# Order of the last two key quads in a fused two-layer kernel's second attention, and of its last division

## The diff under test

The last two quads of every group change places, and the turn of the last outputs moves ahead by one in the list that TensorE and VectorE both follow at the end.

```diff
         KEY_ORDER = [b for j in range(TT // 2) for b in (j, TT - 1 - j)]
         QUADS = [(j, c) for j in KEY_ORDER for c in range(j * P // BANK, HALVES)]
+        QUADS[-2:] = QUADS[:-3:-1]
         UNITS = [(j, c, h) for j, c in QUADS for h in range(HG)]
...
-        LAST_TURNS = [("X", 0, 0), ("X", 0, 1), ("O", G1 - 1, 1), ("X", 1, 0), ("X", 1, 1)]
+        LAST_TURNS = [("X", 0, 0), ("O", G1 - 1, 1), ("X", 0, 1), ("X", 1, 0), ("X", 1, 1)]
```

## What the kernel has to compute

```python
def _L1_attn_ref(x, w_q, w_k, w_v, w_o):      # x: 1 x 1024 x 256
    q = split_heads(x @ w_q)                  # 16 heads of 16
    k = split_heads(x @ w_k)
    v = split_heads(x @ w_v)
    scores = jnp.einsum('bhqd,bhkd->bhqk', q, k) * scale
    scores = jnp.where(causal, scores, -jnp.inf)
    probs = jax.nn.softmax(scores, axis=-1)
    attn = jnp.einsum('bhqk,bhkd->bhqd', probs, v)
    return attn.reshape(b, s, D_MODEL) @ w_o
...
x = x + _L1_attn_ref(xn, ...) + _L1_ffn_ref(xn, ...)
```

## Where the time went without the edit

| what | before |
|---|---|
| median of 3 runs | 715.48 us |
| lowest to highest | 710.91 to 716.78 us |
| the profiled execution, its own time | 715.46 us |
| its span in the trace | 713.7 us |
| TensorE matmul busy | 674.2 us (94%) |
| VectorE busy | 542.4 us (76%) |
| ScalarE busy | 454.8 us (64%) |
| GpSimd busy | 206.7 us (29%) |
| chain that ended last, TensorE / VectorE / ScalarE | 78% / 10% / 4% |

### Profiler output for the unedited kernel

One profiled execution on the slowest core, in us unless ns is written; L12 is line 12 of the kernel. 1 busy time (PEld: TensorE's weight loads), 2 busy tenths in 40 slices (PEclk: granted clock), 3 DMA queues, 4 the chain that ended last, 5 costly groups with the idle time before them and its releaser, 6 DMA issues.

```text
span 713.7 us, 11635 instructions
## 1 busy us (share of the span) xinstructions
PE 674.2 (94%) x4232; PEld 495.6 (69%) x4232; DVE 542.4 (76%) x948; ACT 454.8 (64%) x909; POOL 206.7 (29%) x233
## 2 busy tenths in 40 slices
PE   7999999999999999999999999998979898999796
PEld 4788888788888888888888888786634443333225
DVE  6588888798987788887889993868577787787303
ACT  2687676787776878766877871647332365666673
POOL 4233121351322233213221126735173411212120
PEclk9999999999999999999999999999998999999999
DMA  5200102100101101100000106206998000000001
GB/s 192 93 1 1 30 17 53 61 2 15 28 4 52 62 1 31 16 16 0 2 16 16 16 17 178 59 1 147 209 204 150 2 1 2 1 3 1 1 1 60
DMA packets 18712, 31.45 MB, mean 44 GB/s; under 512 B 4392, under 2 KB 9512, under 8 KB 18528
## 3 DMA queue, kind: packets, MB, share of 16 engines
q1 hardware_dynamic: 18224, 28.35, 16.4%
q0 software_dynamic: 432, 2.36, 1.6%
HBM read 28.72 MB, written 4.24 MB: 46 GB/s over the span
## 4 chain that ended last, share of the span: by engine, by line
PE 78%; DVE 10%; ACT 4%; issue 3%; POOL 3%; DMA 2%; SPq 1%; POOLq 0%; DVEq 0%; ACTq 0%
PE ps L1494 67%; PE ps L1611 10%; DVE low L1381 3%; POOL xhid L873 2%; ACT pt L1116 1%; DMA qs<-rows 1%; DVE xhid L1439 1%; DVE xn L1163 1%; ACT prob L1008 1%; DVE stats L1145 1%; DVE acc L1305 1%; SPq L731 1%; DMA acc<-x 1%; PE ps L1780 0%; PE ps L1509 0%
## 5 line engine op out<-in xcount | busy, mean ns | idle before, releaser
L1022 ACT ACTIVATE pth<-ps 128x512 fp32r<-128x512 f32 x144 | 84.2, 599 | 53.4 <-PE ps L1611 39.5
L788 POOL CAST oh<-on 128x512 fp32r<-128x512 f32 x32 | 26.2, 818 | 291.9 <-DVE on L1282 184.5
L1381 DVE TENSOR_REDUCE low<-ps 128x1 f32<-128x512 f32 (+3 forms) x192 | 95.8, 550 | 19.1 <-PE ps L1494 18.9
L1266 DVE TENSOR_TENSOR ptl<-ps,pth 128x512 fp32r<-128x512 f32 x144 | 96.7, 684 | 16.0 <-ACT pth L1022 15.6
L1116 ACT ACTIVATE pt<-ps 128x512 f32<-128x512 f32 (+3 forms) x192 | 81.4, 496 | 42.9 <-PE ps L1494 42.1
L1255 DVE TENSOR_REDUCE nmin<-ps 128x1 f32<-128x640 f32 (+6 forms) x88 | 89.8, 1022 | 18.2 <-PE ps L1494 17.5
L1008 ACT ACTIVATE prob<-ps,nmin 128x128 f32<-128x128 f32 (+7 forms) x128 | 94.2, 746 | 12.7 <-DVE nmin L1255 12.5
L1194 DVE COPY_PREDICATED w<-from_on,lut_sb 128x544 f32<-128x544 int16 x120 | 98.5, 857 | 0.1
L981 ACT ACTIVATE from_on<-idxb,below 128x544 bf16<-128x544 bf16 x120 | 85.1, 746 | 0.7 <-DVE w L1194 0.7
L1611 PE MATMUL ps<-ident,prob 128*128 128x128 f32 x576 | 82.0, 273 | 0.0
L1611 PEld LDWEIGHTS ps<-ident,prob 128*128 128x128 f32 x576 | 66.5, 141 | 8.1 <-DVE ptl L1266 0.4
(11 more groups left out here) (220 smaller groups left out, 1529.3 us busy)
## 6 DMA issues: line engine op xcount, KB each, us to landing
rbc<-sums SPq DMA_DIRECT2D x16, 256.0 KB, 3.8
qs<-scratch SPq DMA_DIRECT2D x24, 128.0 KB, 9.7
ks<-scratch SPq DMA_DIRECT2D x24, 128.0 KB, 11.2
wq_st<-wqk SPq DMA_DIRECT2D x4, 640.0 KB, 5.9
idx_st<-idx SPq DMA_DIRECT2D x4, 544.0 KB, 4.5
wo_st<-wo SPq DMA_DIRECT2D x4, 512.0 KB, 3.6
share<-shares SPq DMA_DIRECT2D x4, 512.0 KB, 7.6
acc<-x SPq DMA_DIRECT2D x2, 512.0 KB, 4.5
```

What stands on the lines that cost most here:

```text
L788: pool.tensor_copy(oh[:, u % 2, :], on[:]).then_inc(osplit, 1)
L1022: act.activation(pth[:, b % PT_RING, :], src, ACT.Copy).then_inc(tr_h, 1)
L1266: dve.tensor_tensor(ptl[:, b % PT_RING, :], ps[:, T_BANK + ENTRY_NO[key] % 2, :], f32(pth[:, b % PT_RING, :]), ALU.subtract).then_inc(tr_l, 1)
L1381: dve.tensor_reduce(dst, ps[:, bank:bank + -(-width // BANK), :].rearrange("p b n -> p (b n)")[:, 0:width], AX_X, ALU.min).then_inc(a_min, 1)
```

## On the chip

New time over old: 1.0058, so slower.

| | before | after |
|---|---|---|
| median of 12 runs each | 715.41 us | 719.88 us |
| lowest to highest | 710.91 to 719.11 us | 716.23 to 724.10 us |
| ratio after to before, 95% interval | | 1.0058, 1.0030 to 1.0086 |
| the profiled execution, its own time | 715.46 us | 723.62 us |
| its span in the trace | 713.7 us | 721.9 us |

The kernel became slower by 719.88 - 715.41 = 4.5 us. The profiled pair is 8.2 us apart: its run of after is one of the slower ones, and 1.7 us of the difference lie ahead of the changed part (the first exponential of the second attention starts at 569.28 us before and 570.99 us after, behind instructions that the change does not touch).

The account below looks back on a forecast made before the run. TensorE was taken to set the pace in the second attention. +1.2 us at the three changes of group and about +0.4 us at the end gave +1.6 us at most; +0.8 was taken: 716.2 us, range 712.8 to 718.8.

Parts of the forecast that it names:

- The place of the loss: Changes of group, second attention: quad 10's weighing falls behind the next group's first score, so TensorE stands 1.06 us longer each.
- the price of the order alone: Each of three changes of group: 1.06 us lost, 0.67 us won, net +0.39 us, +1.2 us in all.
- the earlier last one: Changes of group: last weighing at unit 47 instead of 49, so TensorE's 0.67 us wait behind ScalarE's output copy goes.
- The end: After the last group: earlier last weighing against the division now on the first projection's path, net about +0.4 us.
- the last weighing: End of kernel: unmasked it could start about 0.8 us sooner, but back-to-back weighings leave some 0.2 us won.
- the division between the two subtractions: End: the last division, 0.70 us, now stands between the small-part subtractions that the first projection waits for.
- has the same work left: Changes of group: after standing 1.06 us longer behind the minima rows' transfer, TensorE has unchanged work to do.
- the sum of 1.6 us: Changes of group and end together: +1.6 us at most.
- slack elsewhere: Whole kernel: slack such as waits for VectorE swallows part of the +1.6 us, leaving +0.8 us.
- The rival: Changes of group: minima rows land before TensorE arrives, 1.06 us not lost, 712.7 us; faster by over 1%: chance 0.02.
- The 0.8 us that it put for the end: End, in the way to the other side: the unmasked last weighing starts sooner and wins 0.8 us.

## Looking back

### Why the prediction was wrong

The forecast was slower by 0.8 us, at 716.2 us (range 712.8 to 718.8). The time went the forecast way but more than five times as far, to 719.88 us.

**The main cause.** One weighing of 1.06 us (TensorE's product of one quad's exponentials with the values), which had kept TensorE at work ahead of its wait for the transfer of the next group's minima rows, came to stand behind that wait. The wait grew from 4.7 to 6.8 us over the three changes of group, and behind it the granted clock fell to its lower level more often: over the stretches of 13 to 18 us around the three changes it averaged 0.91, 0.81 and 0.88 in the profiled execution, against 1.00, 1.00 and 0.87 before, and five of the six weighings behind the three waits took 1.5 to 1.9 us instead of 1.06. Two runs show it. With that weighing alone moved two units later in the kernel before, from unit 43 to 45 (a unit being one head of a quad), and nothing else, the kernel took 719.51 us against 714.93 beside it. With the change whole and seven idle products, whose result is overwritten, put ahead of the wait, it took 714.44 us instead of 719.88, and in its profiled execution the clock stayed at 1.00 through all three changes of group.

The Trainium skill says in "TensorE: Matmul & The Clock Gate", section "HAM oscillation — how this bites in real kernels", that a wait for a transfer between bursts of matmuls can put the array back to half rate, so that the next burst starts cold. At the second change of group the trace agrees: 0.98 granted from 640 to 642 us, with 0.47 us of work, then 0.50 for the 6 us that followed.

**What held.** The place of the loss was right: ahead of the next group's first score. So, in the main, was the price of the order alone, which was put at +1.06 us for the moved weighing and -0.67 us for the earlier last one, +0.39 us at each change of group and +1.2 us in all. At the first change of group, with the clock at 1.00 in each of the three kernels compared, moving the first weighing alone cost 16.88 - 15.78 = +1.10 us, and the whole change with the wait filled 16.39 - 15.78 = +0.61 us, so the last weighing gave back 0.49 us. At the second, with the clock at 1.00 too, the whole change with the wait filled cost 14.81 - 14.48 = +0.33 us. At the third it cost nothing: with idle products in both, the change took 12.27 us and the kernel before 12.30. That makes 0.9 us of the 1.2. The end was right too: -0.2 us was put for the last weighing and +0.6 us for the division between the two subtractions. The swap alone measured -0.36 us there, the new turns alone +0.64, and both +0.35, against the +0.4 forecast.

**The step that failed** is "has the same work left": the work behind the wait was priced at the durations of before, 1.06 us a weighing, as if the clock could not move. The trace of before already showed that it could move. At its third change of group, behind a wait of 1.90 us, a weighing of the same size took 1.94 us at a granted clock of 0.50; the timeline and the stretch:

```profile
671.28 2.16 PE L1494 MATMUL ps<-qs,ks 99*128 99x512 bf16 x5 [1.90 <-DMA qs<-rows]
673.37 1.94 PE L1494 MATMUL ps<-pt,vg 128*32 128x512 f32 x8
```

```profile
672.00:674.00 2.00, 1.93 (x7) 0.41 (x10) 0.00 (x0) 1.27 (x3) 0.00 (x0) 0.50 0.00 0
```

With the idle products in the kernel before, that third stretch went from 13.46 to 12.30 us. The missed term, taken as the change's stretches less those of the change with the wait filled, is 1.69 + 3.02 + 1.68 = 6.4 us in the profiled execution. Of that the kernel before paid 13.46 - 12.30 = 1.2 us at its third change, so 5.2 us are new in the profiled pair. How the 4.5 us between the medians divide into clock and order was not measured; the profiled execution of the change, at 723.62 us, is one of its longer ones. Taking only half of the sum of 1.6 us for slack elsewhere was a guess and a small part of the error: with the clock up the order costs 0.9 us at the changes and 0.35 us at the end, so it makes about 0.5 us of the 3.7 us by which the forecast fell short.

**The spread fits.** Of the 12 runs of the change, the five with a mean clock of 0.990 took 717.8 us on average, and the seven at 0.981 to 0.988 took 721.6. So a lower clock goes with a longer time. The clock of a run is a mean over the whole kernel, and it can fall elsewhere too. Over all runs of each kernel it averaged 0.985 and 0.987 where the weighing stands behind the bare wait (the quads swapped alone, the change, the weighing moved alone: medians of 719.5 to 719.9 us), 0.989 to 0.990 in the kernel before and with the closing turns alone changed (714.93 to 717.21), and 0.993 to 0.994 with the idle products or with the weighing put ahead of the wait again (711.57 to 714.81).

**The rival.** The way to the other side was that the minima rows land before TensorE gets to them, so that the 1.06 us are not lost. They did not: TensorE waited 2.77, 1.89 and 2.14 us for them. With the change whole but the weighing one unit earlier, ahead of the wait, the kernel took 711.57 us against 715.98 beside it. So the whole change was worth 4.4 us once its moved weighing was kept in front. Part of that is the clock, which stayed at 1.00 at the third change of group, where it had fallen before (11.26 us against 13.46). Part is the order: at the second change, with the clock at 1.00 in both kernels, the stretch took 13.78 us against 14.48, and these 0.70 us are close to the 0.67 us that the prediction had put for the earlier last weighing. The 0.8 us that it put for the end did not come: the end took 17.98 us against 17.62. The profiled execution of this kernel, at 716.51 us, is its longest, so the traces do not show all of the 4.4 us. The quad's mask on GpSimd was no obstacle there.

### What to carry to other kernels

Before work is moved across a TensorE wait, look at how long the engine then stands and at the granted clock in the 2 us stretches behind it: at the second change of group 0.81 us more of waiting (1.89 us against 1.08) came with a stretch that was 3.35 us longer. If a wait can't be shortened, keep real work ahead of it; seven products whose result is thrown away were already as good as undoing the loss here. A reordering that gains should be checked for every instruction that it carries along: one unit in the place of one weighing made the difference between 719.88 and 711.57 us.

### What had not been expected of the hardware

The fall of the clock does not follow from the length of one wait. A wait of 2.77 us at the first change was followed by 0.50 in the change (from 608 to 610 us), but by 1.00 throughout in the kernel with the weighing alone moved; a wait of 1.69 us in the kernel before left the clock up (1.00 around its first change), and one of 1.78 us in the kernel with the whole change but its weighing put ahead of the wait was followed by a weighing of 1.94 us. What else it depends on stays open. In the change the fall at the first change of group came late: the first weighing behind the wait, at 606.74 us, still took 1.07 us, and the second, at 609.66 us, took 1.80 us.

The Trainium skill, "TensorE: Matmul & The Clock Gate", section "What's actually happening", describes half rate as the default that activity releases. By that the array should stay slow for a while after work resumes, and the trace agrees: from 644 to 648 us TensorE was busy without a gap and still at 0.50, and from 650 us on the clock was at 1.00 again.
